# A bias moved from TensorE's products to an addition on GpSimd, and row statistics finished in wide operations

## The edit

`b2` is no longer added by a product of ones and a bias row in each of the four tiles. A copy of `b2` stands on all 125 partitions, and GpSimd adds it to the four tiles of x once they are loaded; VectorE's addition of the products waits for that in place of the load. The four operations on a group's row statistics that stood behind the dot products are gone from the group: scale and dot product go straight into `stat`, and the rest is done for 368 columns and later for 32 columns at once.

```diff
+        b2_row = sb("b2_row", [R, D])
...
+            gp.dma_start(b2_row[:, :], b2.rearrange("(a d) -> a d", a=1).broadcast_to([R, D])).then_inc(q["bias_ld"], 16)
...
+            pool.wait_ge(q["bias_ld"], 16 * 7)
             pool.wait_ge(q["blk_idx"], 1)
...
+            def bias_b(g, s, turn):
+                pool.wait_ge(b[f"x{s}"], 32 * (turn + 1))
+                gp.tensor_tensor(X[0:R, s], X[0:R, s], b2_row[:, None, :].broadcast_to([R, TN, D]), ALU.add).then_inc(b["xb"], 1)
+
             for g in range(4):
                 gather_h(g, g % 2, g < 2)
+                if g >= 2:
+                    bias_b(g - 2, g % 2, 0)
             with pool.Fori(2, NG // 2) as i:
                 for s in range(2):
                     gather_h(2 * i + s, s, False)
+                    bias_b(2 * i + (s - 2), s, i - 1)
+            for s in range(2):
+                bias_b(NG - 2 + s, s, NG // 2 - 1)
...
             def x1_b(g, s, turn, spread=False):
                 dve.wait_ge(b["D"], g + 1)
-                dve.wait_ge(b[f"x{s}"], 32 * (turn + 1))
+                dve.wait_ge(b["xb"], g + 1)
...
             def router_b(g, s, ends=True):
 
                 dve.wait_ge(b["sqrt"], g + 1)
-                v.reciprocal(RR[0:R, s, 0:TN], RT[0:R, s, 0:TN]).then_inc(b["rstd"], 1)
+                rstd = stat[:, ds(TN * g, TN), 1]
+                v.reciprocal(rstd, RT[0:R, s, 0:TN]).then_inc(b["rstd"], 1)
                 dve.wait_ge(b["rstd"], g + 1)
-                v.tensor_scalar(RP[0:R, s, 0:TN], RR[0:R, s, 0:TN], 1.0, None, ALU.add)
-                v.scalar_tensor_tensor(NMR[0:R, s, 0:TN], MV[0:R, s, 0:TN, 0], -1.0, RR[0:R, s, 0:TN],
+                v.tensor_scalar(RP[0:R, s, 0:TN], rstd, 1.0, None, ALU.add)
+                v.scalar_tensor_tensor(NMR[0:R, s, 0:TN], MV[0:R, s, 0:TN, 0], -1.0, rstd,
                                        ALU.mult, ALU.mult).then_inc(b["nmr"], 1)
-                dots(s).then_inc(b["dot"], 1)
+                v.tensor_copy(stat[:, ds(TN * g, TN), 0], MV[0:R, s, 0:TN, 0])
+                dots(s, lambda k: stat[:, ds(TN * g + k, 1), 2]).then_inc(b["dot"], 1)
                 if ends:
                     edge_ends(g + 4, s, b, False)
-                dve.wait_ge(b["dot"], g + 1)
-                v.reciprocal(rcp[:, s, :], RP[0:R, s, 0:TN])
-                v.tensor_tensor(wdot[:, s, :], wdot[:, s, :], RR[0:R, s, 0:TN], ALU.mult).then_inc(b["prod"], 1)
-                v.tensor_copy(stat[:, ds(TN * g, TN), 0], MV[0:R, s, 0:TN, 0])
-                dve.wait_ge(b["prod"], g + 1)
-                v.tensor_tensor(stat[:, ds(TN * g, TN), 1], RR[0:R, s, 0:TN], rcp[:, s, :], ALU.mult)
-                v.tensor_scalar(stat[:, ds(TN * g, TN), 2], wdot[:, s, :], br_col[:, 0:1], None, ALU.add).then_inc(b["tab"], 1)
+
+            def finish_stats(first, end, groups):
+
+                scale, router, scrap = stat[:, first:end, 1], stat[:, first:end, 2], stage[0:R, 0:end - first]
+                dve.wait_ge(b["dot"], groups)
+                after(v.tensor_scalar(scrap, scale, 1.0, None, ALU.add), b["prod"])
+                v.tensor_tensor(router, router, scale, ALU.mult)
+                after(v.reciprocal(scrap, scrap), b["prod"])
+                v.tensor_tensor(scale, scale, scrap, ALU.mult)
+                after(v.tensor_scalar(router, router, br_col[:, 0:1], None, ALU.add), b["tab"])
...
+            finish_stats(0, HEAD_COLS, HEAD_GROUPS)
             turn_b(NG - 6, 0, NG // 2 - 3, False, spread=True)
...
             dve.wait_ge(b["base"], NG)
+            finish_stats(HEAD_COLS, NC, NG)
             repair(fb, True)
...
-                dense(s, 0, "w2l", "w2r", b["D"], asked)
+                dense(s, None, "w2l", "w2r", b["D"], asked)
```

More of the change, by code:

```diff
@@ L171, in gnn_ffn_kernel @@
         fa, fb = sems("fa_", fix_names), sems("fb_", fix_names)
-        b = sems("b_", "h0 h1 x0 x1 ga0 ga1 st0 st1 idx S Sw T A D hi lo x1s stats aggr sqrt rstd nmr dot prod tab base")
+        b = sems("b_", "xb h0 h1 x0 x1 ga0 ga1 st0 st1 idx S Sw T A D hi lo x1s stats aggr sqrt rstd nmr dot prod tab base")
         c = sems("c_", "step counted total cand octs over8 over rest_in stat_out max8 tab8 idx sidx g0 g1 sc0 sc1 "
@@ L347, in _ @@
                 load_xb(g - 1, (g - 1) % 2, False)
-            sp.wait_ge(b["tab"], HEAD_GROUPS)
+            sp.wait_ge(b["tab"], 1)
             for s in range(2):
@@ L359, in _ @@
                 sp.wait_ge(b[f"st{s}"], 32 * (NG // 2))
-            sp.wait_ge(b["tab"], NG)
+            sp.wait_ge(b["tab"], 2)
             repair(fb, True)
@@ L638, in _ @@
             after(v.tensor_copy(stat[:, :, 0].bitcast(i32), src_i), q["rec_done"])
-            dve.wait_ge(q["bias_ld"], 16 * 6)
+            dve.wait_ge(q["bias_ld"], 16 * 7)
             dve.wait_ge(q["w1r"], 1)
@@ L904, in x1_b, with dots @@
                 last.then_inc(b["aggr"], 1)
-            def dots(s):
+            def dots(s, at):
                 for k in range(TN):
                     last = v.scalar_tensor_tensor(G[0:R, s, k, :], X[0:R, s, k, :], MV[0:R, s, k, 0:1], wr_row[:, :],
-                                                  ALU.subtract, ALU.mult, accum_out=wdot[:, s, k:k + 1])
+                                                  ALU.subtract, ALU.mult, accum_out=at(k))
                 return last
@@ L916, in router_rows @@
                 v.scalar_tensor_tensor(NMR[0:R, s, 0:TN], MV[0:R, s, 0:TN, 0], -1.0, RR[0:R, s, 0:TN], ALU.mult, ALU.mult)
-                then(dots(s))
+                then(dots(s, lambda k: wdot[:, s, k:k + 1]))
                 then(v.tensor_tensor(wdot[:, s, :], wdot[:, s, :], RR[0:R, s, 0:TN], ALU.mult))
```

## What the kernel has to compute

```python
def _sage_conv(x, src, tgt, W_l, b, W_r):
    agg = _mean_aggregate(x, src, tgt, x.shape[0])
    return agg @ W_l + b + x @ W_r
...
h = relu(_sage_conv(layernorm(x), src, tgt, W1_l, b1, W1_r))
x1 = x + _sage_conv(h, src, tgt, W2_l, b2, W2_r)        # the second convolution
...
z = layernorm(x1)
weights = z @ wr + br                                    # router
sel = top rows by weights
out = x1 + z;  out[sel] += (gelu(z[sel] @ w1 + b1) @ w2 + b2) * weights[sel]
```

## Where the time went without the edit

| | before |
|---|---|
| median of 3 runs | 3119.7 us (3117.21 to 3120.9) |
| the profiled execution, its own time | 3117.58 us |
| its span in the profile | 3115.8 us |
| TensorE busy | 3010.6 us (97%) |
| VectorE busy | 2341.6 us (75%) |
| ScalarE busy | 1940.2 us (62%) |
| GpSimd busy | 2052.9 us (66%) |
| chain that ended last | PE 76%, POOL 11%, issue 8%, DVE 2% |

### Profiler output for the unedited kernel

How to read it: one execution, slowest core, us unless ns; L and a number is a source line. 1 busy time by engine, 2 the same in 40 slices (tenths; PEclk the granted TensorE clock), 3 DMA queues, 4 the chain that set the end, 5 groups by cost and what they waited for, 6 DMA issues and landing times.

```text
span 3115.8 us, 76806 instructions
## 1 busy us (share of the span) xinstructions
PE 3010.6 (97%) x23436; PEld 2905.3 (93%) x23437; DVE 2341.6 (75%) x7803; ACT 1940.2 (62%) x3933; POOL 2052.9 (66%) x2341
## 2 busy tenths in 40 slices
PE   2999999999998999999999998999999999999998
PEld 2999999999998999999999988898999999989997
DVE  7888888888875999999999987876555555555543
ACT  2988888888884666666666655444544445445443
POOL 5666666666645565656666555777777777777873
PEclk9999999999999999999999999999999999999999
DMA  5777777777766888888888873211222112222220
GB/s 136 189 194 191 194 195 194 195 194 194 192 175 176 239 238 235 241 235 241 232 240 237 238 215 89 51 42 41 48 42 46 41 40 47 43 45 51 45 50 22
DMA packets 471653, 448.14 MB, mean 144 GB/s; under 512 B 172093, under 2 KB 426780, under 8 KB 471574
## 3 DMA queue, kind: packets, MB, share of 16 engines
q1 hardware_dynamic: 341574, 259.34, 29.9%
q0 software_dynamic: 127600, 184.74, 24.8%
q10 hardware_dynamic: 2400, 3.15, 0.3%
HBM read 316.97 MB, written 130.37 MB: 144 GB/s over the span
## 4 chain that ended last, share of the span: by engine, by line
PE 76%; POOL 11%; issue 8%; DVE 2%; DMA 1%; ACT 1%; SPq 1%; POOLq 0%; DVEq 0%; ACTq 0%
PE ps L1514 15%; PE ps L1516 15%; PE ps L1515 15%; PE ps L1528 14%; PE ps L1521 6%; POOL sb_HB L422 4%; PE ps L1668 3%; PE ps L1669 3%; PE ps L1670 3%; POOL sb_SG L422 2%; POOL result L504 2%; POOL rest_rows L511 2%; PE ps L1543 2%; POOL sb_pool_scrap L386 0%; POOL sb_G L422 0%
## 5 line engine op out<-in xcount | busy, mean ns | idle before, releaser
L422 POOL DMA_INDIRECT sb_G<-hidden,sb_idx x500 | 522.8, 1046 | 215.8 <-issue 174.8
L422 POOL DMA_INDIRECT sb_G<-in_x,sb_idx x500 | 523.3, 1047 | 175.4 <-issue 175.1
L714 DVE TENSOR_TENSOR sb_U<-ps,sb_U 128x500 fp32r<-128x500 f32 x800 | 501.7, 670 | 179.9 <-ACT sb_U L1282 179.0
L1282 ACT ACTIVATE sb_U<-ps 128x500 fp32r<-128x500 f32 x800 | 436.3, 587 | 264.3 <-PE ps L1528 200.9
L1528 PE MATMUL ps<-sb_S,sb_G 128*128 128x100 f32 x4000 | 483.2, 277 | 36.2 <-ACT sb_G L1301 21.6
L1528 PEld LDWEIGHTS ps<-sb_S,sb_G 128*128 128x128 f32 x4000 | 470.6, 195 | 37.8 <-issue 20.1
L1161 DVE TENSOR_TENSOR sb_U<-sb_GL,sb_U 128x500 fp32r<-128x500 f32 x408 | 277.5, 682 | 268.6 <-ACT sb_U L1447 266.1
L1514 PE MATMUL ps<-sb_f_hi,sb_U 128*125 128x256 f32 x1632 | 464.5, 285 | 8.0 <-DVE sb_U L1161 7.7
L1515 PE MATMUL ps<-sb_f_lo,sb_U 128*125 128x256 f32 x1632 | 460.0, 282 | 0.0
L1516 PE MATMUL ps<-sb_f_hi,sb_U 128*125 128x256 f32 x1632 | 459.3, 281 | 0.0
L1446 ACT ACTIVATE sb_GL<-ps,sb_fb_col 128x500 f32<-128x500 f32 x408 | 277.4, 680 | 230.8 <-PE ps L1670 185.4
(11 more groups left out here) (303 smaller groups left out, 8719.1 us busy)
## 6 DMA issues: line engine op xcount, KB each, us to landing
sb_X<-in_x SPq DMA_DIRECT2D x200, 448.0 KB
hidden<-sb_O SPq DMA_DIRECT2D x100, 448.0 KB
sb_X<-hidden SPq DMA_DIRECT2D x100, 448.0 KB
result<-sb_O SPq DMA_DIRECT2D x100, 448.0 KB
sb_X<-in_x SPq DMA_DIRECT2D x200, 52.0 KB
sb_edge_tab<-edge_records SPq DMA_DIRECT2D x500, 2.0 KB
sb_G<-in_x,sb_idx POOLq DMA_INDIRECT x500
sb_G<-hidden,sb_idx POOLq DMA_INDIRECT x500
```

The costliest lines, as they stand in the source:

```text
L422: gp.indirect_dma_start(out=out_t[:, j], out_offset=None, in_=table, in_offset=bass.IndirectOffsetOnAxis(ap=offsets[:, j:j + 1], axis=0), ...
L714: v.tensor_tensor(lo[:, s, d, :], banks[bank][:, 0:GN], hi[:, s, d, :].bitcast(fp32), ALU.subtract).then_inc(e["lo"], 1)
L1282: s_.activation((XTH if own else ATH)[:, s, d, :], banks[bank][:, 0:GN], ACT.Copy).then_inc(e["hi"], 1)
```

## Forecast, written ahead of the run

The prediction took GpSimd to become the second convolution's bottleneck: 7.46 us gathers, 2.15 addition and 0.15 waits make 9.76 us a group, 0.50 over before, +50 us in 100 groups. It predicted 3170 us, range 3110 to 3220.

## On the chip

New time over old: 1.0531, so slower.

The changed kernel takes 3291.35 us (median of 4 runs, 3268.3 to 3297.16) against 3118.98 us before: ratio 1.0531, 95% interval 1.0509 to 1.0553. It is 172 us slower. The profiled execution took 3294.93 us, its span is 3293.2 us.

A forecast was written before the change was run, and what follows sets the result against it.

The forecast's parts named there:

- TensorE sets the pace, and four bias products are worth 0.47 us a group: Second convolution: TensorE, without idle time ahead of its groups, could go 0.47 us a group faster, 47 us over 100 groups.
- the forecast's 0.12: Second convolution, TensorE: the time in us that the forecast took for one bias product, four of them dropped a group.
- GpSimd has 1.80 us a group to spare and its addition takes 2.1 to 2.2 us: Second convolution: 1.80 us of GpSimd's 9.26 us a group are idle; adding 125x1024 fp32 was estimated at 2.1 to 2.2 us.
- GpSimd becomes the bottleneck at 9.76 us a group, 50 us in all: Second convolution: gathers 7.46, addition 2.15 and waits 0.15 us make 9.76 us a group, +50 us in 100 groups.
- the forecast's 0.15 us of waits: Second convolution, GpSimd: waits of 0.15 us a group, counted on top of gathers and addition.
- its wait for x (now standing ahead of the next gathers), could add more: Second convolution, GpSimd: the addition's wait for loaded x was named as a possible further loss, without a size.
- VectorE's small operations don't count: VectorE sheds four small operations a group, counted as nothing; the wide ones replacing them cost about a microsecond.
- The strongest way to the other side, an addition at the rate of GpSimd's iota, 1.1 us: GpSimd then needs 8.7 us a group and TensorE's 47 us come through: 3073 us; faster had chance 0.18.

## Afterwards

### Why the forecast missed: the direction was right, the size a third

The forecast was 3170 us, some 50 us more than before; measured were 3291.35 us, 172 us more. The main cause: GpSimd's addition of b2 waits for x in front of the next gathers, and x waits for the results of earlier gathers, so that the waits close into a loop over three groups. In the profiled executions the second convolution takes 1089.1 us in place of 946.5. With additions of the same size at the same place, but of rows without a wait (and the bias products kept), it takes 1018 us; with the additions moved behind one more set of gathers, 1020 us. So of the 143 us some 71 are GpSimd's work, with what it holds up on VectorE, and some 70 are the wait, with all that followed from it. Another 27 us are idle time of TensorE at the hand-over to the last stage.

- *TensorE sets the pace, and four bias products are worth 0.47 us a group.* The first half held for the kernel before, the products are gone, but none of the gain came through (the printed starts give 0.11 us a product; the forecast's 0.12 is within their rounding, and no run has measured the gain). TensorE waits for gathered rows (51.5 us between 1200 and 1700 us), and the stretch holds 47 groups in place of 54.
- *GpSimd has 1.80 us a group to spare and its addition takes 2.1 to 2.2 us.* Right in kind, a little short: the 100 additions have a median of 2.36 us (2.33 to 2.67). The Trainium skill, GPSIMD Engine Reference, section 3.1, gives a time for a two-input addition of 2048 elements from which 2.25 us had been estimated; the trace bears this out within 5%.
- *GpSimd becomes the bottleneck at 9.76 us a group, 50 us in all.* That pace was measured when the addition had no waits: 9.80 us a group, and the kernel 64 us slower than before. In part two terms made up for each other: the addition took 2.41 us there in place of 2.15, and the forecast's 0.15 us of waits, which came from no row, were 0.07 us.
- *"... its wait for x (now standing ahead of the next gathers), could add more."* This is the step that failed. The wait was named and got no term in the sum, and it was worth some 70 us. The kernel's order of waits was enough to follow it round: x needs a free buffer, the buffer needs group g-2's output rows, ScalarE writes these behind group g's neighbour sums, and those need gathers that stand behind an earlier addition. With the addition cut down to one column of 256 (0.22 us) GpSimd still waited for x in 48 of 50 groups, and the kernel took 3234.2 us, where an estimate without this wait gave 3106 us.
- *The hand-over* had no term at all. GpSimd's last two additions waited 8.7 and 9.0 us for x while the first gathers of the last stage, which depend on neither, stood behind them. TensorE was idle for 27.25 us; with these gathers put ahead of the additions it was idle for 8.04 us.
- *VectorE's small operations don't count.* Nearly so: with only the part on the row statistics changed the kernel took 3126.4 us against 3122.5 us, 0.17% slower. The forecast had about one microsecond for it.
- *The strongest way to the other side, an addition at the rate of GpSimd's iota, 1.1 us,* did not occur; the addition took 2.36 us, twice that.

Two things stay open. The last stage took 6.5 us longer: 3.4 us are a wait of TensorE for the SP queue's go-ahead, and 1.9 us were lost up to the second set of transposes (34.67 us in place of 32.74), where TensorE's granted clock was 0.50 in the first 8.3 us behind its idle time, against 1.00 in the first 14 us before; some 1 us is not assigned. And an operation of VectorE that the addition holds up (below) stands inside the loop. That it is not the main part of the wait's cost is likely, since it is held up most where the addition has no wait (1180 ns in the mean, in the kernel that took 3186.4 us) and hardly where the addition is cut down to one column (204 ns, 3234.2 us); what it alone adds to the changed kernel was not isolated.

### What to carry to other kernels

Before work is put on an engine that issues prefetches, add up its whole cycle and compare it with the pace of the bottleneck: here 7.46 us of gathers left 1.80 us of a group's 9.26, and 2.36 us went in. Then ask what the new operation waits for: on an engine that works in order, everything behind it takes over that wait, and if the thing waited for depends on the prefetches behind, a loop closes that can be slower than any engine's work. Such an operation belongs at a point of the program where its input has long arrived, and not ahead of the first prefetches of the next stage.

### What the runs showed of the hardware

A VectorE operation on four columns was held up by GpSimd's addition. In the kernel with additions of rows that nobody waits for, the operation that adds 1.0 to the scales took 1180 ns in the mean between 1200 and 1700 us, against 171 ns in the kernel before. In the changed kernel it is held up less often (387 ns in the mean, 171 ns at the median). One case in the timeline of the changed kernel, GpSimd first:
```profile
1515.40 2.41 POOL L486 TENSOR_TENSOR sb_X<-sb_X,sb_b_row 125x1024 f32<-125x1024 f32 x1
```
and VectorE in the same stretch:
```profile
1515.52 0.18 DVE L940 RECIPROCAL sb_stat<-sb_RT 125x4 f32 x1 [0.97 <-ACT sb_RT L1409]
1515.74 2.12 DVE L942 TENSOR_SCALAR sb_RP<-sb_stat 125x4 f32 x1
1517.77 0.15 DVE L943 SCALAR_TENSOR_TENSOR sb_NMR<-sb_MV,sb_stat 125x4 f32<-125x4 f32 x1
```
The operation of 2.12 us ends at 1517.86 us, when the addition does at 1517.81; the reciprocal just ahead of it began inside the same addition and was not held up. The Trainium skill, SBUF — State Buffer, section "Who interferes with whom", has it that an operation of VectorE in a mode with two ports and one of GpSimd exclude each other: the one that issues first keeps the shared ports for its whole instruction. These rows agree, as the addition began first; they do not show which mode VectorE was in.

After two of its idle stretches TensorE worked at a lower clock. Three stretches of the changed kernel, the first and the last right behind 3.6 and 3.9 us without work (us, then the busy time of PE, PEld, DVE, ACT and POOL with their instructions, the mean granted clock, the busy share of the DMA engines, GB/s):
```profile
1509.10:1513.20 4.10, 4.06 (x22) 4.09 (x23) 2.93 (x11) 0.59 (x1) 3.18 (x4) 0.58 1.09 311
1519.60:1522.00 2.40, 2.40 (x24) 2.40 (x23) 2.16 (x6) 1.90 (x4) 1.79 (x3) 1.00 0.56 137
1543.40:1547.40 4.00, 4.00 (x21) 4.00 (x22) 2.71 (x11) 0.59 (x1) 3.09 (x4) 0.57 1.11 310
```
The same 20 products took 4.07 us at 0.58 of full speed, mostly at the lower level of 1.2 GHz, and 2.38 us at 1.00, the full 2.4 GHz. A wait for gathers of 3.6 us thus cost 5.3 us. Behind a shorter idle time of 1.90 us the 20 products took 2.45 us, at a granted clock of 1.00.

The time also became less steady: four runs of the changed kernel span 3268.3 to 3297.16 us, four of the kernel before 3117.21 to 3120.9 us. Why was not isolated.
